# The end of the second edge layer of a four-layer GNN: norm and split in groups of three tiles behind the products, the degrees as a 129th column

## The diff under test

`n2` and `split2` become one block. It works on groups of three tiles (17 groups, the last of one tile). `bn2_row` gets a 129th column, set to one by GpSimd at the block's start, and the second product writes 129 columns, so the degree of a tile comes out beside its sums; the 49 degree products go. For each group VectorE and ScalarE run the whole of norm and split, spread over four steps: in step `u` VectorE works on group `u` (degree, add, sum, centre), on `u-1` (sum of squares, variance, reciprocal, relu and scale in one instruction), on `u-2` (first gap) and on `u-3` (second gap). The relu moves from ScalarE to VectorE. `pO` has four banks. At the end `dinv`'s root and reciprocal are taken once.

```diff
+            @block.gpsimd
+            def _(pool):
+                pool.memset(bn2_row[:, D:D + 1], 1.0).then_inc(s_ones, 1)
             @block.tensor
             def _(pe):
-                for t in range(NT):
-                    nc.tensor.matmul(pD[:, t:t + 1], typeT[:, t * P:(t + 1) * P], ones[0:TP, 0:1],
-                                     start=True, stop=True).then_inc(s_D, 1)
-                for q in range(QUADS):
...
+                pe.wait_ge(s_ones, 1)
+                for u in range(THIRDS):
+                    if u >= 4:
+                        pe.wait_ge(s_x, u - 3)
+                    for i, t in enumerate(third(u)):
+                        to = pO[:, u % 4, i * (D + 1):(i + 1) * (D + 1)]
+                        nc.tensor.matmul(to[:, 0:D], acc[:, t * P:(t + 1) * P], wn2[:, :], start=True, stop=False,
+                                         skip_group_check=True)
+                        last = nc.tensor.matmul(to, typeT[:, t * P:(t + 1) * P], bn2_row[:, :], start=False, stop=True,
+                                                skip_group_check=True)
                     last.then_inc(s_O, 1)
             @block.vector
             def _(dve):
...
+                for u in range(THIRDS + 3):
+                    if u < THIRDS:
+                        n = len(third(u))
+                        got = pO[:, u % 4, 0:n * (D + 1)].rearrange("p (t d) -> p t d", d=D + 1)
+                        dve.wait_ge(s_O, u + 1)
+                        nc.vector.tensor_scalar(of(dinv, u).unsqueeze(2), got[:, :, D:D + 1], 1.0, 1.0, ALU.add, ALU.max)
+                        nc.vector.tensor_tensor(of(x, u), of(x, u), got[:, :, 0:D], ALU.add).then_inc(s_x, 1)
+                    v = u - 1
+                    if 0 <= v < THIRDS:
+                        dve.wait_ge(s_squared, v + 1)
+                        nc.vector.tensor_reduce(of(ssq, v), square[:, v % 2, 0:len(third(v)), :], AXX, ALU.add).then_inc(s_ssq, 1)
+                    if u < THIRDS:
+                        dve.wait_ge(s_x, u + 1)
+                        nc.vector.tensor_reduce(of(mean, u), of(x, u), AXX, ALU.add).then_inc(s_sum, 1)
+                    if 0 <= v < THIRDS:
+                        dve.wait_ge(s_ssq, v + 1)
+                        nc.vector.tensor_scalar(of(var, v), of(ssq, v), 1.0 / D, EPS, ALU.mult, ALU.add).then_inc(s_var, 1)
+                    if u < THIRDS:
+                        dve.wait_ge(s_sum, u + 1)
+                        nc.vector.scalar_tensor_tensor(of(h, u), of(mean, u).unsqueeze(2).to_broadcast([P, n, D]), -1.0 / D,
+                                                       of(x, u), ALU.mult, ALU.add).then_inc(s_centered, 1)
+                    if 0 <= u - 3:
+                        w = u - 3
+                        dve.wait_ge(s_part[1], w + 1)
...
+                        nc.vector.tensor_tensor(g, g, of(left_parts[1], w), ALU.subtract).then_inc(s_gap[1], 1)
+                    if 0 <= v < THIRDS:
+                        dve.wait_ge(s_std, v + 1)
+                        nc.vector.reciprocal(of(rstd, v), of(std, v)).then_inc(s_rstd, 1)
+                    if 0 <= u - 2 < THIRDS:
+                        w = u - 2
+                        dve.wait_ge(s_part[0], w + 1)
+                        if w >= 3:
+                            dve.wait_ge(s_part[2], w - 2)
+                        nc.vector.tensor_tensor(gap[:, w % 3, 0:len(third(w)), :], of(h, w), of(left_parts[0], w),
+                                                ALU.subtract).then_inc(s_gap[0], 1)
+                    if 0 <= v < THIRDS:
+                        dve.wait_ge(s_rstd, v + 1)
+                        nc.vector.scalar_tensor_tensor(of(h, v), of(h, v), 0.0,
...
+                                                       ALU.max, ALU.mult).then_inc(s_h, 1)
                 dve.wait_ge(s_root, 1)
+                nc.vector.reciprocal(dinv[:, :], dinv[:, :])
             @block.scalar
             def _(act):
+                def part(k, w, source):
+                    nc.scalar.activation(of(left_parts[k], w), source, ACT.Copy).then_inc(s_part[k], 1)
+                for u in range(THIRDS + 4):
+                    if 0 <= u - 3 < THIRDS:
...
+                        part(1, w, gap[:, w % 3, 0:len(third(w)), :])
+                    if 0 <= u - 4:
...
+                        part(2, w, gap[:, w % 3, 0:len(third(w)), :])
...
+                        nc.scalar.activation(of(std, v), of(var, v), ACT.Sqrt).then_inc(s_std, 1)
...
+                        nc.scalar.activation(square[:, u % 2, 0:len(third(u)), :], of(h, u), ACT.Square).then_inc(s_squared, 1)
...
+                        part(0, v, of(h, v))
+                    if u == THIRDS:
+                        act.wait_ge(s_x, THIRDS)
+                        nc.scalar.activation(dinv[:, :], dinv[:, :], ACT.Sqrt).then_inc(s_root, 1)
```

```diff
-            parts = [sbuf(l2, f"parts2{k}", [P, NT, D], BF16)[:, :, :] for k in range(3)]
-            split_all("split2", parts)
+            parts = left_parts
...
-                    sp.dma_start(staged[:, half, :], src_idx[:, bass.ds(r * (NB * J), NB * J)]).then_inc(index_in[half], 16)
+                    sp.dma_start(staged[:, half, :], A["src_cols"][:, bass.ds(r * (NB * J), NB * J)]).then_inc(index_in[half], 16)
```

More of the change, by code:

```diff
@@ L99, in bass_gnn, with lender, lend @@
         h = sbuf(root, "h", [P, NT, D])
+        parts_mem = sbuf(root, "parts", [P, 3 * NT * D // 2])
+        left_parts = [parts_mem[:, k * (NP // 2):(k + 1) * (NP // 2)].bitcast(BF16)
+                      .rearrange("p (t d) -> p t d", d=D) for k in range(3)]
+        def lender():
+            at = [0]
+            def lend(words, dt=F32):
+                at[0] += words
+                assert at[0] <= 3 * NT * D // 2
+                v = parts_mem[:, at[0] - words:at[0]]
+                return v if dt == F32 else v.bitcast(dt)
+            return lend
         more = sbuf(root, "more", [1, 1], I32)
@@ L812, in bass_gnn @@
             with ExitStack() as st:
[L813 to L816, removed]
+                rows = lend0(2 * NB * J * D).rearrange("p (b j d) -> p b j d", j=J, d=D)
+                staged = lend0(2 * NB * J, I32).rearrange("p (k c) -> p k c", k=2)
+                onehot = lend0(NB * J * W).rearrange("p (b j w) -> p b j w", j=J, w=W)
+                pairs = pair_tiles(st, "e0", NB, lend0)
                 block_out = [h[:, :, :].bitcast(BF16),
@@ L1173, in bass_gnn @@
             type_i = sbuf(st, "type_i", [P, COLS], I32)
-            rows = sbuf(st, "e1_rows", [P, 2 * NB, J, D])
-            staged = sbuf(st, "e1_staged", [P, 2, NB * J], I32)
+            lend1 = lender()
+            rows = lend1(2 * NB * J * D).rearrange("p (b j d) -> p b j d", j=J, d=D)
+            staged = lend1(2 * NB * J, I32).rearrange("p (k c) -> p k c", k=2)
             onehot = sbuf(st, "e1_onehot", [P, NB, J, W])
@@ L1397, in _, with third @@
                 run_steps(dve, step, load_meta, ADD)
+        THIRDS = -(-NT // 3)
+        def third(u):
+            return range(3 * u, min(3 * u + 3, NT))
         with ExitStack() as st:
[L1401 to L1404, removed]
+            gap = sbuf(st, "n2_gap", [P, 3, 3, D])
+            pO = psum(st, "p2O", [P, 4, BANK])
+            s_ones, s_O, s_x, s_sum, s_centered, s_squared, s_ssq, s_var, s_std, s_rstd, s_h = (
+                sem(st, f"n2_{n}") for n in ("ones", "O", "x", "sum", "centered", "squared", "ssq", "var", "std", "rstd", "h"))
+            s_part = [sem(st, f"n2_part{k}") for k in range(3)]
+            s_gap = [sem(st, f"n2_gap{k}") for k in (1, 2)]
+            s_root = sem(st, "n2_root")
@@ L1405, in bass_gnn, with of @@
             st.callback(clear_semaphores)
             block = st.enter_context(nc.Block())
+            def of(tile, u):
+                return tile[:, third(u)[0]:third(u)[-1] + 1]
+            @block.gpsimd
+            def _(pool):
+                pool.memset(bn2_row[:, D:D + 1], 1.0).then_inc(s_ones, 1)
             @block.tensor
             def _(pe):
[L1410 to L1412 removed]
@@ L1423, in _ @@
             def _(dve):
[L1424 to L1433, removed]
@@ L1760, in bass_gnn @@
         h_b = h[:, :, :].rearrange("p t d -> p (t d)").bitcast(BF16)
-        parts = [[sbuf(root, f"parts3{k}", [P, NT, D], BF16)[:, :, :] for k in range(3)],
+        parts = [left_parts,
                  [v.rearrange("p (t d) -> p t d", d=D) for v in
```

63 lines of the change are left out of this document (39 added, 24 removed).

## The program it belongs to

```
h = relu(layernorm(x))
ef  = (relu(edge_attr @ We1 + be1) @ We2 + be2) * sigmoid(t @ Wt + bt)
msg = relu(concat(h[src], ef) @ Wn1 + bn1) @ Wn2 + bn2
x   = x + segment_sum(msg, dst) + h
h = relu(layernorm(x))            # input of layer L2 (a GRU over summed neighbours)
...
deg = in-degree + 1               # L3, graph convolutions: dinv = 1/sqrt(max(deg, 1))
```

## Baseline

| | |
|---|---|
| median of three runs | 6476.04 us (6473.61 to 6477.31) |
| profiled execution, its own time | 6473.09 us |
| its span, first to last instruction | 6471.3 us |
| TensorE busy, of the span | 72% |
| VectorE busy | 41% |
| ScalarE busy | 22% |
| GpSimd busy | 48% |
| mean granted TensorE clock | 0.762 of 2.4 GHz |

### One profiled run, no edit

One profiled execution on the slowest core, in us unless ns is written; L12 is line 12 of the kernel. 1 busy time (PEld: TensorE's weight loads), 2 busy tenths in 40 slices (PEclk: granted clock), 3 DMA queues, 4 the chain that ended last, 5 costly groups with the idle time before them and its releaser, 6 DMA issues. The chain is left out here.

```text
span 6471.3 us, 90519 instructions
## 1 busy us (share of the span) xinstructions
PE 4680.4 (72%) x25880; PEld 3137.8 (48%) x25881; DVE 2656.4 (41%) x5995; ACT 1449.9 (22%) x2542; POOL 3123.8 (48%) x3318
## 2 busy tenths in 40 slices
PE   1755555555555538888888888889599599899898
PEld 0444444444444435555555555556244344444444
DVE  4666666666666644444444444442311400000000
ACT  2111111111111123333333333331211201111000
POOL 3177777777777737777777777772000000000000
PEclk5855555555555568888888888886799799999999
DMA  3432233323323324444444444441444165555555
GB/s 98 170 93 92 93 92 93 93 92 93 93 93 93 94 79 131 134 133 132 132 131 130 130 130 130 130 130 41 140 155 158 39 218 193 168 193 193 170 193 155
DMA packets 337459, 817.56 MB, mean 126 GB/s; under 512 B 126730, under 2 KB 147748, under 8 KB 321174
## 3 DMA queue, kind: packets, MB, share of 16 engines
q1 hardware_dynamic: 218110, 516.64, 23.8%
q0 software_dynamic: 105568, 215.74, 12.2%
q10 hardware_dynamic: 13696, 84.07, 3.5%
HBM read 700.32 MB, written 114.23 MB: 126 GB/s over the span
## 5 line engine op out<-in xcount | busy, mean ns | idle before, releaser
L852 POOL DMA_INDIRECT e_rows<-scratch_table,e_staged x1616 | 1524.6, 943 | 658.1 <-issue 492.2
L1267 POOL DMA_INDIRECT e_rows<-scratch_table,e_staged x1616 | 1537.2, 951 | 587.6 <-issue 485.2
L171 PE MATMUL e_win<-e_onehot,e_rows 128*128 128x64 f32 x3232 | 783.0, 424 | 987.7 <-DMA e_rows<-scratch_table,e_staged 966.8
L171 PEld LDWEIGHTS e_win<-e_onehot,e_rows 128*128 128x128 f32 x3232 | 720.2, 328 | 1057.3 <-issue 1027.3
L1565 PE MATMUL c_sums<-ring,parts 128*128 128x512 bf16 (+1 forms) x3822 | 790.1, 368 | 80.9 <-DMA c_bias<-in_conv_b 80.9
L1375 DVE TENSOR_TENSOR e_z<-e_p,e_rows 128x512 f32<-128x512 f32 x404 | 279.3, 691 | 1155.1 <-PE e_p L1318 956.6
L1789 POOL DMA_DIRECT2D c_w<-in_convT x3 | 1.6, 535 | 1442.5 <-POOLq L77 1442.5
L1565 PEld LDWEIGHTS c_sums<-ring,parts 128*128 128x128 bf16 x3822 | 361.8, 98 | 490.1 <-DMA c_bias<-in_conv_b 81.5
L171 PEld LDWEIGHTS e_win<-e_onehot,e_msg 128*128 128x128 f32 x3232 | 477.2, 212 | 247.8 <-issue 218.0
L1298 PE MATMUL e_p<-h,we 64*128 64x512 f32 x808 | 282.8, 782 | 364.0 <-DMA h<-in_edge_T 359.9
L208 DVE TENSOR_SCALAR e_onehot<-e_iota,dst_rel,weight 128x64 f32<-128x64 f32 x1616 | 443.2, 336 | 244.7 <-issue 244.1
(11 more groups left out here) (236 smaller groups left out, 4792.2 us busy)
## 6 DMA issues: line engine op xcount, KB each, us to landing
ring<-scratch_counts SPq DMA_DIRECT2D x336, 896.0 KB, 4.7
h<-in_time_rows SPq DMA_DIRECT2D x101, 1024.0 KB
e_rows<-scratch_table,e_staged POOLq DMA_INDIRECT x3232
h<-in_edge_T SPq DMA_DIRECT2D x101, 512.0 KB, 4.2
scratch_counts<-h ACTq DMA_DIRECT2D x12, 3136.0 KB, 10.4
scratch_counts<-type_mem ACTq DMA_DIRECT2D x12, 3136.0 KB, 10.4
scratch_table<-table_tile SPq DMA_DIRECT2D x49, 512.0 KB, 2.6
ring<-scratch_counts SPq DMA_DIRECT2D x28, 224.0 KB, 2.9
```

The costliest lines, as they stand in the source:

```text
L171: last = nc.tensor.matmul(win[:, 0:W], rows[:, j, :], onehot[:, j, :], start=(j == 0), stop=(j == J - 1))
L852: pool.indirect_dma_start(rows[:, half * NB + b, j, :], None, A["table0"], bass.IndirectOffsetOnAxis(ap=staged[:, half, b * J + j:b * J + ...
L1267: pool.indirect_dma_start(rows[:, half * NB + b, j, :], None, A["table1"], bass.IndirectOffsetOnAxis(ap=staged[:, half, b * J + j:b * J + ...
```

## Forecast, written ahead of the run

Bound: a 145.3 us stage of three stretches in a row, each with one engine at work. Memset 0.2 + products 71.0 + tail 11.3 = 82.5 us replace it, saving 62.8: 6476.0 - 62.8 = 6413, range 6404 to 6431.

## Timing with the edit

Run time went down by 0.99%.

The median goes from 6476.68 us (6473.61 to 6478.91) to 6411.78 us (6410.39 to 6416.15): a ratio of 0.9901 [0.9886, 0.9917], 64.9 us. The forecast was 6413. The profiled execution of the kernel after took 6412.4 us, with a span of 6410.6.

What follows compares the result with a forecast made beforehand.

Steps and rivals of the forecast that it cites:

- The bound: Stage between second edge layer and GRU layer: 145.3 us, three stretches in a row, each with one engine at work.
- Products: TensorE's products of `acc` and biases: number and order stay, 1.447 us a tile, 71.0 us; 129th column taken as nothing.
- VectorE's step: VectorE's work per group of 384 columns: 3.96 us in a stream, under TensorE's 4.34, so hidden behind it.
- The choice between alone and stream: Pricing VectorE's step by durations, 4.60 to 4.84 us, or start to start, 3.96; the forecast took 3.96.
- the first rival: VectorE late in the norm and split steps, 4.60 to 4.84 us against 4.34: 6417 to 6421; chance 0.22.
- The tail: Norm and split work left after the stage's last product: 11.3 us, bounds 8.7 and 14.
- Lent memory: Memory borrowed by stages: changes addresses, no instruction and no wait; priced at nothing.
- VectorE as the bound: Same as the first rival: VectorE's step exceeds TensorE's 4.34 us, price 4 to 8 us; chance 0.22.
- The rising clock: TensorE's clock rises in the stage, so VectorE's 3.96 us a step counts: 8.3 us less, 6405; chance 0.06.
- The missing overlap: Engines wait for each other every step, a group costs 6.9 us, only 28 us saved: 6448; chance 0.04.
- The stalled gathers: In `e1`, DRAM index loads landing beyond 18.6 us of cover stall GpSimd; at 19.4 us 76 us, 6489; chance 0.02.
- e1: The second edge layer, ahead of the changed stage; forecast to last as long as before, gathers 1.25 us apart.

Runs made afterwards that it cites:

- the index load held back: Kernel after the change, with each index load of the second edge layer delayed until three of the previous round's four row batches landed: 6414.88 us, ratio 0.9906.
- the biases first: Kernel after the change, with each group's three bias products ahead of its three sums: 6397.41 us, ratio 0.9877; repeated, 6397.86 us.

## Afterwards

### Why the prediction was right, step by step

*The bound.* The stage was three stretches in a row, and all its time was on the path. (The prediction's first reading was wrong: TensorE's row has no 2, but 9 in the 28th slice and 5 in the 29th. Nothing hung on it, since the windows give the stretches.) Putting back the first stretch cost 20.7 us of the stage, taking the third out of the products' cover 43.4. Together these two are 64.1, and the change took 64.0 off the stage.

*Products: 71.0 forecast, 71.28 measured.* A tile takes (4510.07 - 4440.32) / 48 = 1.453 us from start to start, 1.447 before. The 129th column isn't what makes the 0.3 us between them: with the same column the products take 70.96 us where the degrees are put back, and as much with the index load held back, just as before. So it shows no cost, as forecast. Why the products take one time or the other is open. The memset: 0.14 us from its start to the first product, for 0.2.

*VectorE's step: 3.96 us forecast, 3.52 measured*, and this is the term that was mis-sized. The wide instructions follow each other at 0.44 to 0.47 us and the three small ones take 0.08 to 0.12. Of the 0.44 too much, 0.18 are the two sums, 0.12 the two `scalar_tensor_tensor`, priced at 0.53 from one of 512 columns, 0.10 the small ones and 0.04 the two-operand ones. The sums were priced at 0.55 each because "three in a row took 3.24, so a stream saves nothing". That row hid a wait. A narrower window of the kernel before shows its first two sums by themselves:

```profile
4546.35 2.07 DVE L136 TENSOR_REDUCE ssq<-square 128x7 f32<-128x896 f32 x2
```

They take 2.07 us, so the second started 0.99 behind the first; the third started at 4548.50, when its square had ended at 4547.52 + 0.95 = 4548.47. A count of instructions in one row says nothing of a stream where each may have waited for another engine. The error did no harm since VectorE was under TensorE's pace either way; it would have mattered with the biases first, where VectorE is the bound and 3.96 would have put the stage some 16 times 0.44 = 7 us too high.

*The choice between alone and stream* decided between the forecast and the first rival, and stream was right. The Trainium skill's page VectorE: DVE Perf Modes, section on the TRN2 errata, has both numbers. Its (N + 151) / 0.96 gives 557 ns at 384 columns, the duration seen here (0.53 to 0.56). Its errata table's 58 + FD cycles give 460 ns, the distance from start to start seen here (0.46), though the page doesn't call it that. In this stage an engine that always has a next instruction is priced by the second.

*The tail: 11.3 us forecast, 9.93 measured*, within its bounds of 8.7 and 14. VectorE's step of group 15 ends 2.2 us behind the last product (forecast 2.5), step 16 at 4.9 (5.7), the root at 6.4 (7.4), the last scaling at 7.2 (8.3). 0.8 of the 1.4 us come from the step that was priced too long; the order, and ScalarE's being late from step 16 on, came out as written: three waits of VectorE for parts, 1.9 us.

*The sum: 82.5 forecast, 81.4 measured* from the memset on. The profiled execution came out at 6412.4 for 6410.3: 1.1 us less in the stage, and 3 us more in the GRU layer. That the median came within 1.2 us of 6413 is in part luck, since the GRU layer alone scatters by 3.5; the fair comparison is the stage, 64.0 us saved for 62.8.

*What was priced at nothing.* The table load ran at 4447.15 in ScalarE's idle first steps. The first index load is 2.54 us from issue to gather for 2.5, and from the first gather to the stage's first product pass 2037.2 us (4440.32 - 2403.15), 2037.9 before. Lent memory shows in no stretch: the table's differences leave it no more than the scatter.

*The rivals.* VectorE as the bound: one step further, at groups of one tile. The rising clock: not here, nor where TensorE was busy without a gap. The Trainium skill's page TensorE: Matmul & The Clock Gate, Part 1, has it otherwise, with full clock for a TensorE that is kept busy; the windows, at 0.50, decide. The missing overlap: VectorE waits for ScalarE three times, all in the tail; ScalarE waits for VectorE in most steps, and since it has time to spare that costs nothing. The stalled gathers: refuted with 3.7 us of cover. (Their price at 19.4 us is 0.8 times 98 = 78 us and not 76; the rival stays where it was.)

What the prediction did not see is that TensorE's pace, taken as given, was to more than a quarter stalls that another order of six products removes (1.20 of 4.36 us).

### What to carry to other kernels

Where engines work one after another in a stage, add up each engine's work per group and find the longest: the stage after an overlap is that engine's time plus the tail of the last group. Price a full engine from start to start of neighbours that wait for nothing, checked for hidden waits, and not from durations. When the overlap stands, the bound engine's own order is next: putting products of one kind side by side gave 15 us more here, and moving one instruction to the least busy of the three engines another 5.

### What the runs showed of the hardware

- Each change between a product with 16-row weights and one with 128-row weights cost TensorE 0.30 us (0.22 of it visible as an idle weight load), at the 1.2 GHz level; neighbours of one kind cost nothing of the sort.
- TensorE's clock stayed at 0.50 through 45 us of fp32 products in which the profile shows it busy without a gap. It isn't the fp32 type alone: from 4200 to 4250 us of the kernel before, in `e1`, most of whose products are fp32, the granted clock was 0.90, with TensorE busy for 40.3 of 50 us. In the GRU layer it rose from 0.50 behind the first bf16 matmuls, at a moment that differs by about 2 us between the two profiles shown. What decides it isn't shown here.
- VectorE, where it didn't wait, started its next instruction 0.44 to 0.47 us behind one of 384 columns, which lasts 0.55, and 0.19 to 0.21 behind one of 128 columns (groups of one tile), which lasts 0.28.
